# Attention and dequantised linear layer on one core: scales by head group, a reordered first stage and hand-over, row maxima transposed as two-byte columns

**Trace summary.** How to read it: one execution, slowest core, us unless ns; L and a number is a source line. 1 busy time by engine, 2 the same in 40 slices (tenths; PEclk the granted TensorE clock), 3 DMA queues, 4 the chain that set the end, 5 groups by cost and what they waited for, 6 DMA issues and landing times.

```text
span 1313.2 us, 28666 instructions
## 1 busy us (share of the span) xinstructions
PE 1270.7 (97%) x10712; PEld 698.8 (53%) x10712; DVE 983.1 (75%) x2253; ACT 758.1 (58%) x1303; POOL 838.6 (64%) x568
## 2 busy tenths in 40 slices
PE   6987999999999998999999999999999999999998
PEld 3444444444444444665566566566555665655543
DVE  7675489886556776888888888888888888888221
ACT  5555111112222146888887878878878877877600
POOL 1232133324334236998999999999999999999700
PEclk9988999999999998999999999999999999999999
DMA  7746965633646446576753333343484465432241
GB/s 276 264 131 132 202 190 169 199 121 111 221 149 184 136 118 71 67 116 109 98 149 123 98 114 98 100 153 125 119 197 127 118 173 108 112 93 70 71 142 55
DMA packets 177481, 177.52 MB, mean 135 GB/s; under 512 B 75712, under 2 KB 133056, under 8 KB 177344
## 3 DMA queue, kind: packets, MB, share of 16 engines
q1 hardware_dynamic: 161024, 159.96, 46.4%
q10 hardware_dynamic: 16320, 15.73, 3.7%
HBM read 108.13 MB, written 59.90 MB: 128 GB/s over the span
## 4 chain that ended last, share of the span: by engine, by line
PE 72%; DVE 14%; ACT 4%; issue 4%; DMA 2%; ACTq 2%; POOL 1%; SPq 1%; POOLq 0%; DVEq 0%
PE bank L233 9%; PE bank L234 9%; PE bank L235 9%; PE bank L1509 8%; PE bank L771 8%; PE bank L1148 5%; PE bank L1150 5%; PE bank L1149 5%; PE bank L1537 5%; PE bank L1538 5%; DVE arena L791 3%; DVE arena L1005 2%; ACTq L822 1%; DVE arena L1433 1%; DMA arena<-in_L_attn_wv 1%
## 5 line engine op out<-in xcount | busy, mean ns | idle before, releaser
L1289 POOL TENSOR_TENSOR arena<-arena 128x768 f16<-128x768 f32 x384 | 627.6, 1662 | 66.8 <-DVE arena L1433 61.4
L1364 ACT ACTIVATE arena<-bank 128x512 f32<-128x512 f32 x448 | 262.9, 587 | 73.4 <-PE bank L1509 72.6
L788 DVE CUSTOM_DVE_ANT_0 bank<-bank,arena 128x128 f32<-128x128 f32 (+3 forms) x512 | 241.8, 500 | 75.0 <-PE bank L771 75.0
L1371 ACT ACTIVATE arena<-arena 128x768 f16<-128x768 f32 (+1 forms) x320 | 248.3, 776 | 6.1
L233 PE MATMUL bank<-wslot,xnT_h 128*128 128x512 f16 x640 | 243.3, 380 | 1.4 <-ACT xnT_l L1348 1.2
L234 PE MATMUL bank<-wslot,xnT_h 128*128 128x512 f16 x640 | 242.1, 378 | 0.0
L235 PE MATMUL bank<-wslot,xnT_l 128*128 128x512 f16 x640 | 242.1, 378 | 0.0
L1509 PE MATMUL bank<-arena 98*128 98x128 f16 (+3 forms) x1152 | 221.2, 273 | 6.3 <-DMA arena<-arena 5.0
L771 PE MATMUL bank<-arena 96*128 96x512 f16 (+3 forms) x768 | 221.6, 327 | 5.5 <-DVE arena L791 5.5
L953 POOL TENSOR_TENSOR arena<-arena 128x512 f32<-128x512 f32 x32 | 52.0, 1624 | 227.0 <-DVE arena L1028 220.0
L1148 PE MATMUL bank<-xnT_h,arena 128*128 128x512 f16 x512 | 194.0, 379 | 0.1
(11 more groups left out here) (122 smaller groups left out, 1678.0 us busy)
## 6 DMA issues: line engine op xcount, KB each, us to landing
arena<-v_scr SPq DMA_DIRECT2D x64, 130.0 KB, 2.5
arena<-in_L_attn_x SPq DMA_DIRECT2D x16, 512.0 KB, 8.5
q_scr<-arena ACTq DMA_DIRECT2D x64, 128.0 KB
w_scr<-arena SPq DMA_DIRECT2D x32, 256.0 KB, 2.2
arena<-q_scr SPq DMA_DIRECT2D x64, 128.0 KB, 2.6
arena<-k_scr SPq DMA_DIRECT2D x64, 128.0 KB, 2.5
wslot<-w_scr SPq DMA_DIRECT2D x16, 512.0 KB, 4.4
arena<-in_L_attn_x SPq DMA_DIRECT2D x32, 256.0 KB, 3.1
```

What stands on the lines that cost most here:

```text
L1289: nc.gpsimd.tensor_tensor(p_l[:, n % 2, cs], p32[:, cs], p_h[:, n % 2, cs], ALU.subtract).then_inc(s_lop, 1)
L1364: act.activation(p32[:, 512 * u:512 * u + 512], src, ACT.Exp, scale=scale).then_inc(s_exp, 1)
```

**Old kernel.**

| What | Value |
|---|---|
| Time, median of 3 runs | 1314.32 us (1313.18 to 1314.89) |
| The profiled execution: its own time | 1315.12 us |
| Its span | 1313.2 us |
| TensorE busy | 1270.7 us, 97% of the span |
| VectorE busy | 983.1 us, 75% |
| ScalarE busy | 758.1 us, 58% |
| GpSimd busy | 838.6 us, 64% |

**Computes.**

```
xn  = layernorm(x)                                   # x: (2, 1024, 1024) float32
q, k, v = xn @ wq, xn @ wk, xn @ wv                  # 32 heads of 32
q, k = rotary(q), rotary(k)
probs = softmax(where(causal, q @ k.T / sqrt(32), min))
attn = (probs @ v) @ wo
w    = (unpack4(W_q) - zero) * scale                 # groups of 64 along the input axis, (1024, 1024)
out  = x + attn + xn @ w.T
```

**Patch.** First stage: the statistics go in smaller groups of tiles, VectorE no longer subtracts for the first two low parts (GpSimd does it), three buffers replace two for the split parts, TensorE's transposes of the next two tiles stand inside the product with `wv` of a tile, and the eight slabs of `wq` and `wk` are gone. Instead each group of 8 heads has scales of its own, from the maxima of its own 256 columns of each weight: group 0's are found in the first stage, and those of groups 1 to 3 in the second stage, ahead of the group's chunks. The exponential takes the scale of its head's group.

Second stage: the split of the unpacked weight reads the unpacked rows in place, with a bound on its maximum worked out from the zeros and scales; the trip through DRAM (`wf_raw`) and its maxima are gone.

Hand-over: the stores of the last two chunks of k go behind the small DMAs of head 1's maxima in the queue; `v_stage` has three buffers.

Heads: the maxima are split into two-byte columns (`m_cols`, 128 by 16) by ScalarE and VectorE early in the body, transposed together in float16 after unit 3 (before: 128 by 8 in float32 after unit 2), and copied out by one ScalarE instruction, which now stands behind the third `high` of the body instead of the second.

The diff, cut to its core:

```diff
+        GROUPS1 = [(0, 1), (1, 1)] + [(t, 2) for t in range(2, TT, 2)]
...
+        def load_raw(sp, g, w):
+
+            for a in range(2):
+                sp.dma_start(qk_raw[:, w, 4 * a:4 * a + 4], qk_views[w][:, a, :, g * 256:(g + 1) * 256]
+                             ).then_inc(s_raw[w], 16)
+
+        def raw_max(dve, g, w):
+            dve.wait_ge(s_raw[w], 32 * (g + 1))
+            return nc.vector.tensor_reduce(wmx[:, QK[g] + w:QK[g] + w + 1], qk_raw[:, w], AX.XY, ALU.max,
+                                           apply_absolute_value=True)
+
+        def group_scale(dve, chain, g):
+
+            chain(nc.vector.tensor_tensor(exp_scale[:, g:g + 1], w_down[:, QK[g]:QK[g] + 1], w_down[:, QK[g] + 1:QK[g] + 2],
+                                          ALU.mult))
+            return nc.vector.tensor_scalar(exp_scale[:, g:g + 1], exp_scale[:, g:g + 1], 1.0 / (QK_SCALE * XN_SCALE) ** 2,
+                                           float(HD) ** -0.5, ALU.mult, ALU.mult)
+
...
+            for k in range(2):
+                sp.dma_start(xt[:, 0, 512 * k:512 * k + 512], x_tiles[0][:, 512 * k:512 * k + 512]).then_inc(s_x0[k], 16)
+            load_x(1)
+            for j in range(4):
                 sp.dma_start(w_raw[:, 2 * j:2 * j + 2, :], wv_rows(j)).then_inc(s_wv[j], 16)
+            for t in range(2, 10):
                 load_x(t)
             for w in range(2):
+                wv_used(2 * w + 2)
+                load_raw(sp, 0, w)
+            load_x(10)
+            wv_used(6)
             sp.dma_start(cosb, cos_t).then_inc(s_tab, 16)
             sp.dma_start(sinb, sin_t).then_inc(s_tab, 16)
+            for t in range(11, TT):
+                load_x(t)
+            store_v(sp, 0)
...
+            x_low(0)
+            x_low(1)
             pool.wait_ge(s_wmax, 1)
-            pool.partition_all_reduce(w_absmax[:, 2:3], wmx[:, 4:5], P, RMAX).then_inc(s_wall, 1)
-
-
-            pool.wait_ge(s_xl, 2)
-            for t in range(2, TT):
-                if t == 14:
-                    pool.wait_ge(s_bgm, 9)
-                    pool.partition_all_reduce(w_absmax[:, 0:2], wmx[:, 13:15], P, RMAX).then_inc(s_all2, 1)
-                pool.wait_ge(s_xh, t + 1)
-                wait(pool, s_tr, 2 * (t - 1))
-                nc.gpsimd.tensor_tensor(xl[:, t % 2], xt[:, t % 8].rearrange("p (e a) -> p a e", a=2), xh[:, t % 2],
-                                        ALU.subtract).then_inc(s_xl, 1)
+            pool.partition_all_reduce(w_absmax[:, WV:WV + 1], wmx[:, WV:WV + 1], P, RMAX).then_inc(s_wall, 1)
+            for t in range(2, 10):
+                x_low(t)
+            pool.wait_ge(s_gm, 1)
+            pool.partition_all_reduce(w_absmax[:, QK[0]:QK[0] + 2], wmx[:, QK[0]:QK[0] + 2], P, RMAX).then_inc(s_gall, 1)
+            for t in range(10, TT):
+                x_low(t)
...
+            x_high(3)
+            for t in range(2, 8):
+                if t == 2:
+                    deviation(3)
+                    normal(4)
+                    x_high(4)
+                v_high(t - 1)
+                transposed(2 * t - 1)
+                if t == 2:
+                    normal(5)
+                    x_high(5)
+                if t < 7:
+                    deviation(t + 2)
+                transposed(2 * t)
+                if t < 7:
+                    for r in (2 * t + 2, 2 * t + 3):
+                        normal(r)
+                        x_high(r)
+                if t == 6:
+
+                    act.wait_ge(s_xl, 10)
+                    split_high(act, 0, 0)
+            transposed(15)
+            v_high(7)
...
+            for t in range(2):
+                stat(t)
+                variance(t)
+                inverse(t)
             for j in range(4):
                 wv_max(j)
+            nc.vector.tensor_reduce(wmx[:, WV:WV + 1], wmx[:, PART:PART + 4], AX.X, ALU.max).then_inc(s_wmax, 1)
             transposed(0)
             transposed(1)
+            stat(2)
+            stat(3)
+            variance(2)
+            dve.wait_ge(s_wall, 1)
+            pow2_scales(dve, chain, WV, WV + 1)
+            nc.vector.tensor_scalar(v_first_scale[:], w_up[:, WV:WV + 1], V_SCALE, None, ALU.mult).then_inc(s_wup, 1)
+            inverse(2)
+            for c in range(4):
+                wv_low(c)
+            stat(4)
+            for c in range(4, IC):
                 wv_low(c)
             v_low(0)
+            transposed(2)
+            stat(5)
+            variance(3)
+            inverse(3)
+            for t in range(2, 8):
+                v_low(t - 1)
+                if t == 7:
+
+                    dve.wait_ge(s_xl, 12)
+                    split_low(dve, 0, 0)
+                transposed(2 * t - 1)
+                if t == 5:
+                    dve.wait_ge(s_gall, 1)
+                    pow2_scales(dve, chain, QK[0], QK[0] + 2)
+                    group_scale(dve, chain, 0).then_inc(s_up, 1)
+                if t < 7:
+                    stat(2 * t + 2)
+                    stat(2 * t + 3)
+                    variance(t + 2)
+                    inverse(t + 2)
+                transposed(2 * t)
+                if t == 3:
+                    raw_max(dve, 0, 0)
+                    raw_max(dve, 0, 1).then_inc(s_gm, 1)
+            transposed(15)
+            v_low(7)
...
-                if c == IC - 2:
+                if c == 5:
                     transposes(2)
+
             for t in range(2, 8):
-                if t > 2:
-                    transposes(2 * t - 2)
-                transposes(2 * t - 1)
                 pe.wait_ge(s_th, t + 1)
                 pe.wait_ge(s_tl, t + 1)
                 for n in range(2):
                     wait(pe, s_vl0, 2 * (t - 2) + n + 1)
-                    if t == 7 and n == 1:
-                        transposes(14)
-                        transposes(15)
                     for c in range(IC):
                         ins = v_chunk(t, n, c)
-                    ins.then_inc(s_v, 1)
+                        if n == 0 and c == 3:
+                            transposes(2 * t - 1)
+                        if n == 0 and c == IC - 1:
+                            ins.then_inc(s_v, 1)
+                            transposes(2 * t)
+                        if t == 7 and n == 1 and c == 3:
+                            transposes(15)
+                ins.then_inc(s_v, 1)
...
+        RAW_MAX_AT = {n: (g, w) for g in (1, 2, 3) for w, n in enumerate((8 * g - 7, 8 * g - 6))}
+        SCALE_AT = {8 * g - 4: g for g in (1, 2, 3)}
...
         def transpose_max(pe, n):
-            wait(pe, s_mr, n + 1)
+            wait(pe, s_mth, n + 1)
+            wait(pe, s_mtl, n + 1)
 
             wait(pe, s_c[1], n - 2)
-            pe.transpose(turn[1][0:QT, 0:P], row_max, ident32).then_inc(s_mt, 1)
+            pe.transpose(turn[1][:].bitcast(F16)[0:2 * QT, 0:P], m_cols[:, n % 2, :], ident[:]).then_inc(s_mt, 1)
...
         def row_maxima(dve, n):
             wait(dve, s_max, NSEG * (n + 1))
-            wait(dve, s_mt, n)
+
+            wait(dve, s_mth, n)
+            wait(dve, s_mtl, n)
             nc.vector.tensor_reduce(row_max, mx[:, n % 2].rearrange("p a t -> p t a"), AX.X, ALU.max).then_inc(s_mr, 1)
 
         def rows_low(dve, n):
             wait(dve, s_mth, n + 1)
-            if n >= 2:
-                wait(dve, s_mrow[(n - 2) % 4], 32 * ((n - 2) // 4 + 1))
-            nc.vector.scalar_tensor_tensor(mT_l[:, n % 2], turn[1][0:QT, 0:P], -MAX_SCALE, mT_h[:, n % 2],
+            nc.vector.scalar_tensor_tensor(m_cols[:, n % 2, QT:2 * QT], row_max, -MAX_SCALE, m_cols[:, n % 2, 0:QT],
                                            ALU.mult, ALU.subtract).then_inc(s_mtl, 1)
+
+        def rows_high(act, n):
+            wait(act, s_mr, n + 1)
+
+            wait(act, s_mt, n - 1)
+            act.activation(m_cols[:, n % 2, 0:QT], row_max, ACT.Copy, scale=-MAX_SCALE).then_inc(s_mth, 1)
 
         def copy_rows(act, n):
             wait(act, s_mt, n + 1)
             if n >= 2:
 
                 wait(act, s_mrow[(n - 2) % 4], 32 * ((n - 2) // 4 + 1))
-            act.activation(mT_h[:, n % 2], turn[1][0:QT, 0:P], ACT.Copy, scale=-MAX_SCALE).then_inc(s_mth, 1)
+            act.activation(m_rows[:, n % 2], turn[1][:].bitcast(F16)[0:2 * QT, 0:P], ACT.Copy).then_inc(s_mc, 1)
...
+            def scales(g):
+                dve.wait_ge(s_gall, g + 1)
+                pow2_scales(dve, chain, *SCALE_COLUMNS[g])
+                if g == 1:
+                    nc.vector.tensor_scalar(ffn_scale[:], w_down[:, FFN:FFN + 1], 1.0 / XN_SCALE, None, ALU.mult)
+                if g == 2:
+                    chain(nc.vector.tensor_tensor(attn_scale[:], w_down[:, WV:WV + 1], w_down[:, WO:WO + 1], ALU.mult))
+                    nc.vector.tensor_scalar(attn_scale[:], attn_scale[:], 1.0 / (V_SCALE * XN_SCALE), None, ALU.mult)
+                group_scale(dve, chain, g).then_inc(s_up, 1)
...
-                        if n == NGRP * CH - 2 and ab == 0 and c == 3:
```

(182 more changed lines are left out.)

399 lines of the change are left out of this document (148 added, 251 removed).

**After the run.** Slower: a run takes 3.3% more time than it did.

The changed kernel takes 1357.54 us, the kernel before 1314.61 us in the same comparison: the ratio is 1.0329, with a 95% interval from 1.0311 to 1.0347. The change makes the kernel slower by about 43 us. The span of the profiled execution grew from 1313.2 to 1354.7 us, by 41.5 us.

A forecast was written before the change was run, and what follows sets the result against it. The prediction took TensorE to bound the kernel almost everywhere, so only its idle or half-clock time and its own instructions could be saved. Its terms, 13 + 7 + 3 - 2 = 21 us, gave 1293 us, range 1283 to 1306 us.

The forecast's parts named there:

- First stage: From 20 to 130 us: most of TensorE's 14.3 us idle and some 3 us half clock saved, less new gaps: 13 us.
- Hand-over: Between k and the heads: turning the order of head 1's small DMA and the stores of k saves 7 us.
- the sum: Over the whole kernel: 13 + 7 + 3 - 2 = 21 us saved, so 1293 us.
- three places: The first stage (13 us), the hand-over to the heads (7 us) and the heads (3 us saved, 2 us allowed for waits).
- The transpose: In the heads: float16 takes half of float32's 0.11 us, saving 0.05 us x 64 = 3 us.
- The late copy: In a head's body: rows copied about 3 us later, about 1 us slack left; 2 us allowed for some waiting heads.
- strongest way to a slower time: Heads: late copy misses most first units; 64 waits of 0.6 us or more cost 40 us, about 1331 us; slower: 0.09.

**Why the prediction was wrong.**

The forecast was 1293 us, 21 us faster; the kernel takes 1357.5 us, 43 us slower.

**The main cause** is a stage that the sum left out. The forecast took TensorE as the bound almost everywhere, so that only its idle or half-clock time could change; it named three places and put the stage of q and k at nothing, without a further reason. But the change moved work into it: the maxima of three groups' weights, and the splits of the unpacked weight in the same chunks as the unpacking. VectorE and ScalarE wait for each other once a chunk there, for the high part of a weight split; with unpacking or a maximum behind that wait the ring takes 11.8 us, and TensorE's chunk 10.36 us. The backlog ended in a wait of 12.2 us ahead of the last group, with TensorE's granted clock at 0.73 behind it, and the stage took 21.8 us more. Shown: with VectorE's own work moved ahead of its wait, 14.3 of these 21.8 us came back (342.7 instead of 357.0 us). The rest is mostly the late place of the next group's split, which made three waits of up to 2.6 us; putting only that back gave 4.7 us, as the ring stayed, and both together gave 17.7 us (339.3 us). TensorE at 100% before said how much could be won there, not how much could be lost: the number that was missing is the slack of the ring.

**First stage: the direction right, the size too large, the reason only in part.** 13 us were forecast and 10.4 us came; in the five edited kernels, none of whose edits touches this stage, it ended 1 to 2.5 us later than in the changed one, so the gain is 8 to 10 us. The sum counted on most of the 13.6 us in which TensorE's transposes wait for GpSimd, 8.4 us of it once, behind an all-reduce that needs all eight weight slabs. The slabs are gone, but the wait only fell to 5.9 us, 4.4 us of it once, behind the all-reduce that took its place. GpSimd made no subtraction for 13.0 us around the first (111.0 to 124.0 us), and for 14.6 us around the second (75.2 to 89.8 us), though there VectorE had the maxima ready at 73.2 us and ScalarE the next high part at 82.2 us. So the step that failed is to price the slabs and not the all-reduce itself, which stays; that the slabs made it longer isn't shown. And 2.1 us of the gain weren't in the sum: TensorE's first transposes start at 8.3 instead of 10.4 us.

**Hand-over: the reason was right, the sign wrong.** 7 us were to be won, since head 1's small DMA no longer stands behind the stores of k. Its wait of 5.0 us did go. But the stores now stand behind head 1's maxima, for which the queue waited idle for 15 us, and ahead of head 2's; that head waited 11.2 us, and the stretch took 6.6 us more. The step that failed was to follow the queue only to the next head. With the stores put into the idle time of the queue it took 37.8 us, where by the same ends the kernel before took 44.0 us: so most of the forecast gain was there to be had.

**The transpose: the sign wrong.** 3 us were to come from half the streaming time of the float16 form. But its weights are 16 two-byte columns, and their load doesn't hide behind the matmul before: the next matmul starts 0.46 us (0.31 + 0.15) after the one ahead of the transpose, where it was 0.33 us before (0.22 + 0.11). With zeros up to 128 columns it takes 0.27 us, a plain body falls from 11.63 to 11.43 us, and the kernel by 9 us. The step that failed is to price an operation by what it streams and to leave out its load. The Trainium skill, in "TensorE: Matmul & The Clock Gate", section "Weight-path perf modes — Fast Weight Load (FWL) and DoubleRow", states that the fast load is on for 128 weights of a type other than float32. The padded load meets that, but the rows don't show it shorter: 0.096 us, against 0.085 us with 16 columns; what they show is that it begins under the matmul ahead (0.21 and 0.06 us). By that rule the float32 load of 8 columns in the kernel before would be a slow one, but it did hide (0.22 us): the measurement decides, and the width alone isn't the whole reason.

**The three buffers of v: not seen.** The last piece of v shares its buffer with the first linear output, so that VectorE waits for its store, which lies in flight for 8.7 us. One head body took 19.6 instead of 11.8 us. With the turn of the three buffers shifted by one it took 11.6 us.

**The late copy: the feared loss didn't come.** The forecast allowed 2 us for it, and its strongest way to a slower time was that the late copy of the rows misses the next head's first unit in most heads, at 1331 us. The copy moved from 1.1 to 3.0 us behind the transpose, and TensorE waited for that DMA in one head only, for the reason told above. The slower time came, from other places.

**Left over.** Every fourth body, behind a group's high part, took 12.8 instead of 12.2 us, and the next one 11.7 instead of 11.5 us. It isn't ScalarE's late high halves: with them first in the body, and the columns padded, these bodies still took 12.64 and 11.72 us. TensorE waits there for a row maximum of VectorE, about 1 us each time, and ahead of that maximum VectorE is held up while GpSimd subtracts: its cast of the high part ended 0.6 us behind GpSimd's subtraction in both kernels, and began 1.6 us ahead of that end in the changed kernel instead of 1.0 us. What moved the two against each other stays open, and so does the cause of the 11.7 us. With all these places mended together (VectorE's work ahead of its wait, the next group's split put back, the columns padded, the stores moved, the buffers shifted) the kernel took 1311.9 us, a ratio of 0.9978 (0.9966 to 0.9991) to the kernel before; its heads were still 9.4 us longer than before.

**What to carry to other kernels.**

A stage whose busiest engine has no idle time can still lose: before work is moved into it, add up the ring in which the other engines wait for each other once a step, and compare it with the step of the busiest one. An engine's own work belongs ahead of its wait for another engine, not behind it. Where a queue's order is turned, follow it to where it is idle and on to the next users of the same queue; and price a small matmul by its weight load as well as by what it streams.

**What the runs showed of the hardware.**

- A load of 128 by 16 two-byte weights ahead of a float16 transpose began 0.30 us behind the start of the matmul ahead, where one of 128 by 128 such weights and one of 128 by 8 float32 weights began with that matmul. From matmul to transpose it was 0.31 us, against 0.21 and 0.22 us. The matmul behind it was delayed too, 0.15 us against 0.06 us with 128 columns.
- A VectorE instruction of 128 by 8 elements with two operands in SBUF took 1.60 us instead of 0.16 us while GpSimd ran tensor operations back to back. The Trainium skill, in "SBUF — State Buffer", section "SBUF: two separate sides", states that VectorE and GpSimd share a pair of ports as an exclusive lock, wanted by a VectorE instruction with two inputs in SBUF when GpSimd's reads SBUF too, and that whoever starts first keeps it for its whole instruction. The row agrees: the hold-up, 1.4 us, is within one of GpSimd's instructions of 1.7 us. The old form of the same step, which read PSUM and worked on 8 partitions, took 0.27 to 0.28 us in all 64 heads.
- Around one all-reduce of GpSimd in the first stage, recorded as 0.37 us itself, GpSimd made no other tensor operation for 13.0 us in the kernel before and 14.6 us in the changed one.
- A small DMA of the maxima, behind the stores of k and v and one head's loads, took 7.3 us from issue to landing; TensorE's wait for it, 11.2 us, was the longest of the hand-over.
